# Two-layer graph attention on one core: one and two of 16 row gathers staged ahead in the softmaxes, other hand-overs in the first gather, deeper z rings

## Chip, cores, metric

One Trainium2 chip, one core of it. The metric is the device time in microseconds of one execution. PE is TensorE, DVE VectorE, ACT ScalarE, POOL GpSimd, SP SyncE.

## What is computed

x has 6250 nodes of 256 features; 200,000 edges, sorted by destination. The kernel adds to x the sum of a two-layer graph attention and a global attention, and to that a mixture of eight small networks ("experts"). The part that the change touches:

```python
def gat_layer(x, W, a_l, a_r, b, src, dst, num_nodes):
    z = (x @ W).reshape(num_nodes, heads, d)
    el, er = einsum('nhd,hd->nh', z, a_l), einsum('nhd,hd->nh', z, a_r)
    e = leaky_relu(el[src] + er[dst], 0.2)
    m = segment_max(e, dst)
    ex = exp(e - m[dst])
    s = segment_sum(ex, dst)
    return segment_sum(z[src] * (ex / s[dst])[:, :, None], dst) + b
h = relu(gat_layer(layernorm(x), W1, ...))   # 2 heads of 128
out = gat_layer(h, W2, ...)                  # 1 head of 256
```

Beside it runs a linear attention with 8 heads: queries, keys and values from layernorm(x), products of key features summed over all nodes with the values (first gather stage), and each node's query features times these sums (second gather stage).

## The kernel before

The stages follow one another with a barrier between them; every engine has its own instruction list in each, and semaphores order them.

**First stage** (`first_stage`). Loads edges and x, sets out the edges in steps of 128 so that each step holds edges into one block of 128 nodes (1612 steps, rounded to 101 turns of 16 = 1616). GpSimd gathers index rows: 26 to lay out the edges (L264), then 50 rows in five groups of ten (L269), and group g + 2 waits (`s_u`) until VectorE has counted group g (L444, L445). ScalarE and PE normalise and project 50 tiles of x (`normalised`, `transposed`, `z_out`; `turn`, `project`); z goes through two buffers `zs` and is stored to `ztab` by SyncE (L314). On SyncE's queue the stores that zero `er1` and `er2`, and one store of all x to `xtab` (6.4 MB, L308), stand ahead of the z stores.

**Softmax** (`edge_softmax`, once for each layer). Part one: the source term el[src] of all edges, in 101 units of 16 steps. VectorE compares the broadcast source numbers (`l_lo`, 512 KB a unit, SyncE, L657) with each partition's own, which gives `pick` (L726), PE multiplies (L675, L678; it also takes rows `l_far`, loaded by ScalarE's queue, L633), VectorE takes the maximum (L731). Both kinds of loads have four slots. GpSimd scatters the destination terms (50, L618) and gathers the start of each partition (L622). Part two: VectorE scans over [128, 1664] f32 tiles for the segment maximum (L801, L815), then the exponent on ScalarE. GpSimd and SyncE have nothing in it.

**Gather stages** (`gather_and_sum`, `gather_and_mix`). For each step GpSimd gathers 128 rows of z (128 KB) by the edges' sources from `ztab` into a ring of 16 buffers `G` (`gather_rows`, L890; indices for 32 steps are copied by L881), ScalarE scales them by ex (L978, L1282) into `GS`, PE multiplies with a one-hot of the destinations (L1024, L1350) into one of three banks `ps` (two in the second), VectorE adds to `acc` (L1117, L1426). VectorE makes the one-hots for 8 steps at a time (L874). A tile is 32 steps. Into it each engine's list weaves the other attention by step number n. First gather: x normalised at n = 4 on ScalarE, transposed by PE at 9, moved by ScalarE at 12, projected by PE at 14 and 17, taken by VectorE at 15 and 18, norms at 19, 20, root on ScalarE at 23, keys at 26 to 31; in the next tile VectorE makes the key features of head h at n = 4h + 1 (L157) and PE sums them at n = 4h + 3 (L1034), the side sums at 6 (L1042). `acc` is [128, 50, 258] f32, and free of contents that are still needed in both softmaxes.

**Second projection** (`second_projection`). 50 tiles from `acc`: VectorE (`hidden`, L1489, L1493), PE (`turn` L1518, `project` L1525), ScalarE (`transposed` L1544, `z_out` L1549), VectorE (`terms`, L1497), in loops over pairs of tiles, z through two buffers.

`gated` is a wait that goes with an increment of a counter of its own. After the second gather come the experts (`experts`), which the change doesn't touch.

## Time and profile before

| | us |
|---|---|
| runs | 6188.66, 6186.13, 6193.89 (median 6188.66) |
| profiled execution, its own time | 6194.51 |
| its span, first to last instruction | 6192.8 |
| busy PE / VectorE / ScalarE / GpSimd | 5052.3 / 3648.0 / 2807.0 / 3294.8 |
| mean granted clock of TensorE | 0.937 |

How to read it: the span is one profiled execution, the time around it some 2 us more. Busy shares are means over stages with different limits, so the stages have to be taken one by one: 0 to 184 us first stage, to 505 part one of the first softmax, to 587 its scans, to 2647 the first gather, to 2757 the second projection, to 2981 and 3026 the second softmax, to 5058 the second gather, and the experts to the end. The clock is in parts of 2.4 GHz.

### The profile page before, as it was taken

The numbers are of one execution on the slowest core, as the hardware profiler recorded it, in microseconds if no ns is written. First come the engines' busy times: TensorE is split into PE (matmuls) and PEld (weight loads), VectorE is DVE, ScalarE is ACT, GpSimd is POOL, SyncE is SP. The second block draws the span as 40 slices with busy tenths as digits, with TensorE's granted clock in tenths as the row PEclk, the third lists the DMA queues.
The fourth block names the chain that finished last, engine by engine and source line by source line (L and its number), as shares of the span: only waits on it lengthen the run. The fifth ranks groups of instructions, "written<-read, shape, count | busy, mean of one in ns | idle before, by whom it ended". The sixth has DMA issues, their size and how long they took to land. (4 is left out here: it accounts for less than half of the span.)

```text
span 6192.8 us, 139785 instructions
## 1 busy us (share of the span) xinstructions
PE 5052.3 (82%) x33189; PEld 3603.0 (58%) x33189; DVE 3648.0 (59%) x7430; ACT 2807.0 (45%) x6867; POOL 3294.8 (53%) x3539
## 2 busy tenths in 40 slices
PE   5794777777787777759588888888888879999999
PEld 3693444434444444338466666666566648888888
DVE  5788677676766767648766556665555644222222
ACT  4001555555555555520255555555555534444443
POOL 4401777777777777712377777777777740000000
PEclk8896999999999999989799999999999979999999
DMA  6651333333333333338333433333333350000000
GB/s 214 142 182 65 105 110 109 110 111 111 110 109 110 110 110 110 108 73 274 109 115 114 115 113 114 115 114 114 115 115 113 114 156 5 7 5 7 5 7 6
DMA packets 291871, 627.78 MB, mean 101 GB/s; under 512 B 80805, under 2 KB 159267, under 8 KB 291688
## 3 DMA queue, kind: packets, MB, share of 16 engines
q0 software_dynamic: 160832, 428.90, 24.3%
q1 hardware_dynamic: 116660, 195.13, 9.6%
q10 hardware_dynamic: 14328, 3.14, 0.7%
q8 instruction: 23, 0.38, 0.0%
q14 instruction: 28, 0.23, 0.0%
HBM read 582.03 MB, written 44.88 MB: 101 GB/s over the span
## 5 line engine op out<-in xcount | busy, mean ns | idle before, releaser
L890 POOL DMA_INDIRECT g_row<-ztab,g_idx x1616 | 1544.6, 956 | 487.3 <-issue 428.0
L890 POOL DMA_INDIRECT w_row<-ztab,w_idx x1616 | 1531.1, 947 | 486.5 <-issue 428.6
L1350 PE MATMUL w_ps<-w_scaled,w_onehot 128*128 128x257 f32 x3232 | 1128.2, 441 | 348.6 <-ACT w_scaled L1282 232.9
L978 ACT ACTIVATE g_scaled<-g_row,ex 128x128 f32<-128x128 f32 x3232 | 1086.4, 393 | 663.7 <-DMA g_row<-ztab,g_idx 634.3
L1282 ACT ACTIVATE w_scaled<-w_row,ex 128x256 f32<-128x256 f32 x1616 | 812.9, 508 | 861.0 <-DMA w_row<-ztab,w_idx 856.4
L1024 PE MATMUL g_ps<-g_scaled,g_onehot 128*128 128x258 f32 x3232 | 1012.9, 427 | 213.8 <-DVE acc L1117 100.4
L1426 DVE TENSOR_TENSOR acc<-acc,w_ps 128x257 f32 x1616 | 682.2, 422 | 762.9 <-PE w_ps L1350 678.4
L1024 PEld LDWEIGHTS g_ps<-g_scaled,g_onehot 128*128 128x128 f32 x3232 | 594.3, 203 | 779.4 <-ACT g_scaled L978 437.1
L1117 DVE TENSOR_TENSOR acc<-acc,g_ps 128x258 f32 x1616 | 683.7, 423 | 564.5 <-PE g_ps L1024 377.7
L1350 PEld LDWEIGHTS w_ps<-w_scaled,w_onehot 128*128 128x128 f32 x3232 | 531.3, 203 | 676.6 <-ACT w_scaled L1282 541.9
L1034 PE MATMUL g_pK<-g_KF,g_vpad 128*33 128x512 f32 (+2 forms) x800 | 458.1, 658 | 217.8 <-DVE g_KF L157 216.3
L1729 DVE SCALAR_TENSOR_TENSOR acc<-f_pY,f_wt,acc 128x256 f32 (+1 forms) x392 | 172.1, 480 | 787.1 <-PE f_pY L1880 786.7
L1805 ACT ACTIVATE f_h<-f_pH,f_add,f_mul 128x256 f32<-128x256 f32 (+1 forms) x800 | 404.7, 557 | 465.6 <-PE f_pH L1859 464.9
L1337 PEld LDWEIGHTS w_qY<-KVS,w_QT 128*128 128x128 f32 x3136 | 397.8, 191 | 25.3 <-ACT w_QT L1302 12.7
L1337 PE MATMUL w_qY<-KVS,w_QT 128*128 128x33 f32 x3136 | 385.4, 267 | 0.0
L1859 PE MATMUL f_pH<-f_h,f_w 128*128 128x256 f32 (+1 forms) x1600 | 375.2, 377 | 2.9 <-ACT f_h L1805 2.3
L1859 PE MATMUL f_pH<-f_xT,f_w 128*128 128x256 f32 (+1 forms) x1600 | 375.0, 378 | 0.9 <-issue 0.9
L1880 PE MATMUL f_pY<-f_wo,f_h 128*128 128x256 f32 x1568 | 373.8, 381 | 0.4 <-ACT f_h L1805 0.4
L1859 PEld LDWEIGHTS f_pH<-f_xT,f_w 128*128 128x128 f32 x1600 | 302.3, 191 | 42.0 <-issue 1.2
L1859 PEld LDWEIGHTS f_pH<-f_h,f_w 128*128 128x128 f32 x1600 | 296.0, 190 | 46.8 <-issue 9.4
L1880 PEld LDWEIGHTS f_pY<-f_wo,f_h 128*128 128x128 f32 x1568 | 293.4, 190 | 46.6 <-issue 9.0
L1323 PE MATMUL w_qT<-ident,w_QF 128*128 128x128 f32 x1764 | 285.7, 287 | 9.8 <-DVE w_QF L157 9.2
(432 smaller groups left out, 6389.7 us busy)
## 6 DMA issues: line engine op xcount, KB each, us to landing
l_loa<-src_lo_d SPq DMA_DIRECT2D x101, 512.0 KB
l_lob<-src_lo_d SPq DMA_DIRECT2D x101, 512.0 KB
g_row<-ztab,g_idx POOLq DMA_INDIRECT x1616
w_row<-ztab,w_idx POOLq DMA_INDIRECT x1616
xtab<-acc SPq DMA_DIRECT2D x1, 6400.0 KB, 22.4
ztab<-zs SPq DMA_DIRECT2D x50, 128.0 KB, 1.8
g_x<-xtab SPq DMA_DIRECT2D x50, 128.0 KB
ztab<-z_zs SPq DMA_DIRECT2D x50, 128.0 KB
```

The source lines that it names most:

```text
L890: pool.indirect_dma_start(G[n][:, :], None, ztab, bass.IndirectOffsetOnAxis(ap=idx[:, slot, first + n:first + n + 1], axis=0)).then_inc(s_ ...
L978: ins = act.activation(GS[:, m, h * w:h * w + w], G[m][:, h * w:h * w + w], ACT.Copy, scale=T["ex"][:, bass.ds(at + n, 1), h])
L1024: pe.matmul(ps[n % NB][:, :], OH[:, m, :], GS[:, m, :], start=True, stop=True).then_inc(s_mm, 1)
L1034: pe.matmul(pK[h % BANKS][0:rows, :], values, KF[:, h % KEPT * MAIN:(h % KEPT + 1) * MAIN], start=False, stop=False, skip_group_check=True ...
L1117: dve.tensor_tensor(to, to, ps[n % NB][:, :], ALU.add).then_inc(s_add, 1)
L1282: act.activation(GS[:, m, 0:C], G[m][:, :], ACT.Copy, scale=T["ex"][:, bass.ds(at + n, 1), 0]).then_inc(s_gs, 1)
L1337: mm = pe.matmul(flat[:, h * V1:(h + nh) * V1], QT[:, g % 3, c % 4, :], rhs, start=False, stop=c == CH - 1, skip_group_check=True)
L1350: pe.matmul(ps[n % NB][:, :], OH[:, m, :], GS[:, m, :], start=True, stop=True).then_inc(s_mm, 1)
L1426: dve.tensor_tensor(to, to, ps[n % NB][:, :], ALU.add).then_inc(s_add, 1)
L1805: ins = act.activation(h[:, e % 2, c, 0:tiles * P], p[e % 2][:, c, 0:tiles * P], ACT.Relu, bias=add[:, layer, k:k + 1], scale=mul[:, layer ...
L1859: mm = pe.matmul(p[e % 2][:, m, 0:tiles * P], w[:, e, c, m * P:m * P + P], h_of(c), start=c == 0, stop=c == 1)
L1880: mm = pe.matmul(pY[e % 2][:, u, :], h2[:, e % 2, c, u * P:u * P + P], wo[:, e, c, :], start=c == 0, stop=c == 1)
```

## The change

- Of each 16 steps, steps 7 and 15 (first gather) and step 15 (second) are no longer gathered by GpSimd in the gather stage. Their rows (202 and 101 steps) are gathered in the softmax into `acc`, in chunks of 8 steps with a ring of 6 chunks, and stored to a table `rows` in DRAM: 18 and 9 chunks (144 and 72 steps) in part one, stored by ScalarE's queue every 3.75 and 6 units from unit 29 and 41 on, and the other 58 and 29 steps in part two, stored by SyncE. In the gather stages SyncE loads them from `rows` into `G`.
- First gather: the woven work is at other steps. x is normalised at n = 18 of the tile before, transposed at 25, moved at 4, projected at 6 and 11, taken at 7 and 12, norms at 14, 15, root at 30, keys at 27 to 31; features still at 4h + 1, their sums at 4h + 5 (the last at n = 1 of the tile after), the side sums at 19.
- First stage: z ring of 6, the loops over tiles written out, the stores of er and x (in five parts) put between z stores; the first two counts of VectorE moved forward, the marking of segment ends moved ahead of the other three.
- Second projection: z ring of 10, loops written out, waits without `gated`. The loop of ScalarE's loads in the softmax is written out too.

```diff
+CHUNK = 8
+CHUNKS = 6
+AHEAD = {"a": ((7, 15), 29, 30, 18), "b": ((15,), 41, 48, 9)}
+
+
+def staged_steps(L):
+
+    return [t * 16 + n for t in range(TURNS) for n in AHEAD[L][0]]
...
+        zs = [z_near[:, n, :] for n in range(2)] + [spare[:, n * C:(n + 1) * C] for n in range(ZS - 2)]
...
-                sp.wait_ge(s_zero, 1)
-                sp.dma_start(D["er1"].rearrange("(p c) h -> p (c h)", c=COLS), zero[:, :]).then_inc(s_ez, 16)
-                for h in range(2):
-                    half = D["er2"][h * P * COLS // 2:(h + 1) * P * COLS // 2, :]
-                    sp.dma_start(half.rearrange("(p c) h -> p (c h)", c=COLS // 2), zero[:, :]).then_inc(s_ez, 16)
+                sp.wait_ge(s_zero, 2)
...
-                for n in range(parts):
-                    sp.wait_ge(s_x[n], 32 if n == parts - 1 else 16)
-                sp.dma_start(xtab[0:NT * P, :].rearrange("(k p) c -> p k c", p=P), X[:, :, :]).then_inc(s_x0, 16)
-                sp.dma_start(qtab[TOK * P:(TOK + 1) * P, :], X[:, NT - 1, :]).then_inc(s_x0, 16)
-                with sp.Fori(0, PAIRS) as i:
-                    for u in range(2):
-
-                        sp.wait_ge(s_zc, i * 2 + (u + 3))
-                        sp.dma_start(ztab[bass.ds(i * (2 * P) + u * P, P), :], zs[:, u, :]).then_inc(s_zd[u], 16)
...
+                for j in range(NT):
+                    sp.wait_ge(s_zc, j + 1)
+                    sp.dma_start(ztab[j * P:(j + 1) * P, :], zs[j % ZS]).then_inc(s_zd[j % ZS], 16)
+                    if j == 3:
+                        sp.wait_ge(s_zero, 1)
+                        sp.dma_start(D["er1"].rearrange("(p c) h -> p (c h)", c=COLS), zero[:, :]).then_inc(s_ez, 16)
+                    if j in (7, 11):
...
+                    if j in range(19, 19 + 6 * parts, 6):
+                        n = (j - 19) // 6
+                        sp.wait_ge(s_x[n], 32 if n == parts - 1 else 16)
+                        sp.dma_start(xtab[n * K * P:(n + 1) * K * P, :].rearrange("(k p) c -> p k c", p=P), X[:, n * K:(n + 1) * K, :]).then_inc(s_x0, 16)
+                        if n == parts - 1:
+                            sp.dma_start(qtab[TOK * P:(TOK + 1) * P, :], X[:, NT - 1, :]).then_inc(s_x0, 16)
...
+                def count(g, J):
+                    cut = slice(g * NG, g * NG + NG)
+                    dve.wait_ge(s_gr[g % 2], 16 * NG * (g // 2 + 1))
+                    for op, to in ((ALU.is_lt, less), (ALU.is_equal, equal)):
+                        ch.link(dve.tensor_tensor(J, GR[g % 2][:, :, :], bcast(T["node"][:, cut], P), op))
+                        ch.link(dve.tensor_reduce(to[:, cut], J, AX_X, ALU.add))
+                    dve.sem_inc(s_u, 1)
+
+                count(0, J[0])
...
+                count(1, J[0])
+                ch.link(dve.tensor_tensor(T["ends"][:, :], dx[:, 2:2 + COLS], dx[:, 1:1 + COLS], ALU.not_equal))
+                ch.link(dve.tensor_scalar(T["ends"][:, :], T["ends"][:, :], -BIG, None, ALU.mult))
+                ch.link(dve.tensor_reduce(T["chain"][:, 1:2], T["ends"][:, :], AX_X, ALU.add))
...
+                for g in range(2, NT // NG):
+                    count(g, J[1])
...
+                    if j >= 2:
+                        pe.wait_ge(s_elr, j - 1)
+                        pe.wait_ge(s_zc, j - 1)
...
+                    act.copy(elr[:, j, :], pZ[j % 2][:, C:C + 4]).then_inc(s_elr, 1)
+                    if j >= ZS:
+                        act.wait_ge(s_zd[j % ZS], j // ZS * 16)
+                    act.copy(zs[j % ZS], pZ[j % 2][:, 0:C]).then_inc(s_zc, 1)
...
+        s_ahead, s_away = [S(*[f"l_{name}{n}" for n in range(CHUNKS)]) for name in ("ahead", "away")]
+        steps = staged_steps(L)
+        chunks = [steps[k:k + CHUNK] for k in range(0, len(steps), CHUNK)]
+        _, begin, pace, first = AHEAD[L]
+
+        def gather_ahead(pool, numbers):
+            for k in numbers:
+                if k >= CHUNKS:
+                    pool.wait_ge(s_away[k % CHUNKS], k // CHUNKS * 16)
+                for j, at in enumerate(chunks[k]):
+                    pool.indirect_dma_start(acc[:, k % CHUNKS * CHUNK + j, 0:C], None, ztab, bass.IndirectOffsetOnAxis(
+                        ap=T["src_of"][:, at:at + 1], axis=0)).then_inc(s_ahead[k % CHUNKS], 16)
+
+        def store_rows(eng, k):
+            size, at = len(chunks[k]), k % CHUNKS * CHUNK
+            eng.wait_ge(s_ahead[k % CHUNKS], (k // CHUNKS * CHUNK + size) * 16)
+            eng.dma_start(D["rows" + L][k * CHUNK * P:(k * CHUNK + size) * P, :].rearrange("(j p) c -> p j c", p=P),
+                          acc[:, at:at + size, 0:C]).then_inc(s_away[k % CHUNKS], 16)
...
+                    gather_ahead(pool, range(first))
...
+                    away = {begin + pace * k // 8: k for k in range(first)}
+                    for u in range(UNITS):
+                        load_far(u)
+                        if u in away:
+                            store_rows(act, away[u])
+                    for u, k in away.items():
+                        if u >= UNITS:
+                            store_rows(act, k)
...
+                @block.gpsimd
+                def _(pool):
+                    gather_ahead(pool, range(first, len(chunks)))
+
+                @block.sync
+                def _(sp):
+                    for k in range(first, len(chunks)):
+                        store_rows(sp, k)
+                    for n in range(CHUNKS):
+                        sp.wait_ge(s_away[n], (len(chunks) - n + CHUNKS - 1) // CHUNKS * 16)
...
+            if n not in AHEAD[L][0]:
+                pool.indirect_dma_start(G[n][:, :], None, ztab, bass.IndirectOffsetOnAxis(
+                    ap=idx[:, slot, first + n:first + n + 1], axis=0)).then_inc(s_row[n], 16)
...
+def load_rows(sp, gated, rows, G, s_gs, s_row, i, n, L):
+
+    places = AHEAD[L][0]
+    each = 2 * len(places)
+    at = bass.ds(i * (each * P) + (n // RING * len(places) + places.index(n % RING)) * P, P)
+    gated(sp, "sp", s_gs, i * ROUND + (n + 1))
+    sp.dma_start(G[n % RING][:, :], rows[at, :]).then_inc(s_row[n % RING], 16)
...
+                def tile(i):
                     sp.wait_ge(s_xs, i + 1)
                     sp.dma_start(xk[:, :], xtab[bass.ds(i * P + P, P), :]).then_inc(s_xl, 16)
+                    for n in AHEAD[L][0]:
+                        load(i, n + RING)
+                    for n in AHEAD[L][0]:
+                        load(i + 1, n)
                     sp.wait_ge(s_qn, i + 1)
                     sp.dma_start(qtab[bass.ds(i * P, P), :], qn[:, :]).then_inc(s_qs, 16)
...
+                act.wait_ge(s_xl, 16)
+                act.activation(xs[:, :], xk[:, :], ACT.Identity, scale=rs[:, 0:1], bias=shift[:, 0:1]).then_inc(s_xs, 1)
...
-                        if n == 12:
-                            act.wait_ge(s_t, i + 2)
+                            act.wait_ge(s_t, i + 1)
                             gated(act, "act", s_q, i * 2 + 2)
                             act.copy(xT[:, :, :], pT[:, :, :]).then_inc(s_xt, 1)
...
+                        if n == 18:
+                            act.wait_ge(s_xl, i * 16 + 32)
+                            gated(act, "act", s_t, i + 1)
+                            act.activation(xs[:, :], xk[:, :], ACT.Identity, scale=rs[:, bass.ds(i + 1, 1)],
+                                           bias=shift[:, bass.ds(i + 1, 1)]).then_inc(s_xs, 1)
+                        if n == 30:
                             act.wait_ge(s_n2, i + 1)
...
+                def tile_sums(i, n, projected):
+
+                    if n == 1:
+                        last_sums(i)
+                    if n == 5:
...
-                    if n % 4 == 3:
-                        key_sums(i, n // 4)
...
+                    if n % 4 == 1 and n > 1:
+                        key_sums(i, n // 4 - 1)
+                    if n == 19:
+                        gated(pe, "pe", s_kf, i * 9 + 11)
+                        gated(pe, "pe", s_qv, i * 2 + (2 + projected))
                         side_sums()
...
                 with pe.Fori(0, TOK) as i:
...
-                        tile_sums(i, n)
...
+                        if n == 25:
+                            pe.wait_ge(s_xs, i + 2)
                             gated(pe, "pe", s_sum, i + 2)
...
+                            turn()
+                        if n == 6:
...
-                        if n == 17:
+                        if n == 11:
...
-                    if n == 0:
+                    if n == 2:
...
-                    if n == 7:
+                    if n == 20:
...
-                    if n == 15:
+                    if n == 7:
...
-                    if n == 18:
+                    if n == 12:
...
-                    if n == 19:
+                    if n == 14:
...
-                    if n == 20:
+                    if n == 15:
...
-                    if n == 26:
+                    if n == 27:
...
-                    if n == 27:
+                    if n == 28:
...
-                        gated(dve, "dve", s_kf, i * 9 + 9)
+                        gated(dve, "dve", s_kf, i * 9 + 18)
...
+                    load(i, 31)
                     sp.wait_ge(s_f16, i + 2)
...
+                    load(i + 1, 15)
...
+        xs, xT, zs = t("z_xs", [P, 2, C]), t("z_xT", [P, 2, 2, P]), t("z_zs", [P, Z2, C])
...
+                for j in range(NT):
+                    sp.wait_ge(s_zc, j + 1)
+                    sp.dma_start(ztab[j * P:(j + 1) * P, :], zs[:, j % Z2, :]).then_inc(s_zd[j % Z2], 16)
...
+                for j in range(NT - 2):
+                    hidden(j + 2)
+                    terms(j)
+                terms(NT - 2)
+                terms(NT - 1)
```

## Rows read from the trace of the kernel before

**Rows 1.** windows: busy us (xcount) of engines, clock, DMA share, GB/s
```profile
186.00:504.00 318.00, 297.76 (x6464) 293.94 (x6464) 257.59 (x230) 0.00 (x0) 52.73 (x50) 0.96 0.59 175
...
588.00:2645.00 2057.00, 1619.46 (x5342) 841.55 (x5342) 1445.34 (x3289) 1134.76 (x3381) 1557.05 (x1666) 0.94 0.38 109
...
2760.00:2977.00 217.00, 176.96 (x6375) 170.77 (x6375) 172.86 (x223) 0.00 (x0) 52.97 (x51) 0.94 0.85 253
...
3027.00:5058.00 2031.00, 1676.00 (x8912) 1231.18 (x8912) 1220.17 (x2462) 1086.04 (x2251) 1542.06 (x1666) 0.94 0.40 114
...
1600.00:1800.00 200.00, 161.21 (x524) 83.09 (x525) 140.14 (x320) 114.63 (x333) 152.40 (x164) 0.93 0.38 111
...
4000.00:4200.00 200.00, 165.86 (x899) 123.31 (x899) 119.68 (x245) 109.03 (x225) 151.96 (x166) 0.96 0.40 114
```

**Rows 2.** page, part 5: busy, mean ns | idle before and its releaser
```profile
L890 POOL DMA_INDIRECT g_row<-ztab,g_idx x1616 | 1544.6, 956 | 487.3 <-issue 428.0
...
L978 ACT ACTIVATE g_scaled<-g_row,ex 128x128 f32<-128x128 f32 x3232 | 1086.4, 393 | 663.7 <-DMA g_row<-ztab,g_idx 634.3
...
L1034 PE MATMUL g_pK<-g_KF,g_vpad 128*33 128x512 f32 (+2 forms) x800 | 458.1, 658 | 217.8 <-DVE g_KF L157 216.3
```

**Rows 3.** tiles g_row and w_row: ns min/median/max, first and last start
```profile
L890 POOL DMA_INDIRECT g_row<-ztab,g_idx x1616: 942/946/1485, 588.8 to 2638.4; - x180
...
L890 POOL DMA_INDIRECT w_row<-ztab,w_idx x1616: 942/946/1061, 3027.5 to 5054.3; - x180
```

**Rows 4.** timeline, POOL near 1436: start, us, instruction [idle <-releaser]
```profile
1435.52 0.22 POOL L881 COPY g_idx<-src_of 128x32 int32 x1
1435.90 1.37 POOL L890 DMA_INDIRECT g_row<-ztab,g_idx  x1 [0.16 <-POOL g_idx L881]
```

**Rows 5.** timeline, DVE, first gather's start: steps 0 and 32
```profile
610.25 0.42 DVE L1117 TENSOR_TENSOR acc<-acc,g_ps 128x258 f32 x1 [0.88 <-PE g_ps L1024]
...
649.98 0.42 DVE L1117 TENSOR_TENSOR acc<-acc,g_ps 128x258 f32 x1
```

**Rows 6.** timeline, DVE, second gather's start: steps 0 and 31
```profile
3043.86 0.42 DVE L1426 TENSOR_TENSOR acc<-acc,w_ps 128x257 f32 x1 [1.26 <-PE w_ps L1350]
...
3078.74 0.42 DVE L1426 TENSOR_TENSOR acc<-acc,w_ps 128x257 f32 x1 [0.33 <-PE w_ps L1350]
```

**Rows 7.** groups by line in window 186 to 504: the scatters
```profile
L618 POOL DMA_INDIRECT er<-elr,first_edge x49 | 52.2, 1065 | 14.9 <-issue 14.9
```

**Rows 8.** DMA view, 50 to 80 us in 40 slices: rate of each
```profile
GB/s 253 172 119 6 100 326 336 341 328 321 366 355 356 371 366 370 371 371 359 371 375 369 359 384 363 373 370 369 362 369 367 329 363 378 318 161 29 206 210 3
```

**Rows 9.** timelines, DVE and POOL, first stage near 88
```profile
87.95 1.89 DVE L418 SCALAR_TENSOR_TENSOR e_b<-starts 128x1664 bf16<-128x1664 f32 x1
...
88.46 2.20 POOL L269 DMA_INDIRECT r_g<-dst_f,row_tile  x1 [0.30 <-issue]
```

**Rows 10.** timelines, DVE and POOL, ends of the scan stage
```profile
505.84 3.69 DVE L801 TENSOR_TENSOR_SCAN l_P10a<-same,l_inita,l_erca 128x1664 f32<-128x1664 f32 x1 [0.54 <-PEq L614]
...
587.50 0.20 POOL L881 COPY g_idx<-src_of 128x32 int32<-128x32 int32 x1 [333.84 <-POOLq L83]
```

**Rows 11.** timelines, POOL, DVE and ACT, first stage
```profile
126.99 2.13 POOL L269 DMA_INDIRECT ex<-dst_f,row_tile  x1 [25.10 <-DVEq L446]
...
107.34 0.60 DVE L425 CAST src_of<-e_pp 128x256 int32<-128x256 f32 x1 [17.20 <-PE e_pp L503]
...
180.34 1.89 DVE L456 TENSOR_REDUCE chain<-ends 128x1 f32<-128x1664 f32 x1
...
76.31 0.37 ACT L552 COPY zs<-p_Z 128x256 f32<-128x256 f32 x1 [26.85 <-DMA ztab<-zs]
...
163.68 0.37 ACT L580 COPY wproj<-p_w 128x256 f32<-128x256 f32 x1 [0.78 <-PE p_w L514]
```

**Rows 12.** timeline, DVE, second projection: two pair starts
```profile
2669.84 0.61 DVE L1489 SCALAR_TENSOR_TENSOR z_xs<-acc,small,gat_bias 128x128 f32<-128x128 f32 x2 [0.70 <-issue]
...
2673.67 0.61 DVE L1489 SCALAR_TENSOR_TENSOR z_xs<-acc,small,gat_bias 128x128 f32<-128x128 f32 x2 [0.70 <-issue]
```

268 lines of the change are left out of this document (119 added, 149 removed).

## Prediction, made before the changed kernel was run

> **What bounds the kernel now.** I read the stages first [rows 1]. Two of eight hold two thirds of the span: the first gather (588 to 2645 us, 2057 us) and the second (3027 to 5058, 2031 us). PE is the busiest engine in both, at 79 and 83%, yet the groups of the page say who is waited for [rows 2]: GpSimd issues 1616 indirect gathers in each, 956 ns long in the first, with another 0.30 us of issue behind each, and ScalarE's scaling sat idle 634 us of the first stage until such a row landed. First and last start of the gathers [rows 3] give a tile of 32 steps: (2638.4 - 588.8) / 1615 x 32 = 40.6 us, and 40.2 in the second stage. 32 x 1.25 = 40.0 of it is one gather right behind the other, the rest an index copy per tile and the longer gather after it, 1.37 us [rows 4]. GpSimd sets the pace, and a gather taken off it is worth 1.25 us, as long as nobody else needs more than what is left.
>
> Who comes next is read where rows are no limit: at a stage's start, when GpSimd has run ahead while VectorE still clears its sums. In the first gather the step-0 addition is at 610.25 us and step 32's at 649.98 [rows 5]: 39.7 us for a tile with rows in store, hardly below GpSimd's 40.6. In the second, 31 steps take 34.9 us [rows 6], so 36.0 a tile. In steady state a tile of the first has 32.7 us of PE and 28.4 of VectorE, of the second 33.2 and 24 (200-us windows over 40.6 and 40.1 us [rows 1]). The 39.7 is therefore no engine's work but the hand-overs between them: PE waited 216 us for VectorE's key features [rows 2], 4.3 us a tile.
>
> **The change, part by part**, against the profiled execution (6194.5 us, span 6192.8; the median of the runs, 6188.7, is 5.8 lower, which I take off at the end).
>
> (1) First gather. Steps 7 and 15 of every 16 leave GpSimd: 202 gathers x 1.25 = 252 us. They come as 128-KB loads by SyncE, which waits for the freed slot 16 steps ahead; its order (next x tile, slots 23 and 31, then 7 and 15 of the next tile, then the query store) has every wait reached in the order of the steps, so they are hidden by some 17 us of lead. GpSimd's tile becomes 40.6 - 5.0 = 35.6 us. The new hand-overs put a feature four steps ahead of its sum, not two, start the transposes a tile early and give the root 15 steps: 39.7 - 4.3 = 35.4, the same as GpSimd's. Two equal limits meet badly, so I take 36.0: (40.6 - 36.0) x 50.5 tiles = **-229**. Ends: -252, and -43 where 39.7 stays.
>
> (2) Second gather. 101 gathers x 1.25 = 126. GpSimd's tile, 37.7, stays above the consumers' 36.0, and the order of work is unchanged: **-122**, ends -100 and -126.
>
> (3) Staging while PE finds the source terms (186 to 504 and 2760 to 2977 us). 144 and 72 gathers follow the 50 scatters. These took 1065 ns + 0.30 [rows 7], so 144 x 1.37 = 197 us from 253 ends at 450, before that stage's end at 501; 72 x 1.37 = 99 ends in the second near 2927, before 2977. The one-row gather of the initial terms now waits behind them on GpSimd's queue, and only the next stage needs it. ScalarE's queue gets 18 and 9 stores of 1 MB, ahead of the next row loads of PE's operands: PE has them four units early, so there are about 3 x 2.9 = 8.6 us (5.9 in the second) to hide a store. What rests is the DMA engines. The first stage moves 175 GB/s x 318 us = 55.7 MB [rows 1], nearly all in the 294 us that PE is at work, 189 GB/s. It gets 288 transfers of 131 KB, 37.7 MB. For some 130 us loads, gathers (131 KB per 1.37 us) and stores (1.05 MB per 10.8 us) want 189 + 96 + 97 = 382 GB/s together. The second moves 253 x 217 = 54.9 MB and 18.9 more, 73.8 MB in the 197 us that it is at work, 375 GB/s. The highest rate that the trace holds for long is 363 to 375, in the big x store [rows 8]. At 368 the first lacks 130 x 14 / 368 = 5 us, the second needs 73.8 / 0.368 = 201 us, +4, and its first 48 gathers come in one bunch at 1.37 us, before any store, on top of what is its densest load: 10 more. I take **+5** and **+14**; ends 0 and +25, 0 and +40 (at 330 GB/s the second would need 224, +27).
>
> The Trainium skill, "DMA: Bandwidth & Descriptors" (Specifications), puts a core's HBM share at about 358 GB/s. By it, as an estimate, the second would need 73.8 / 0.358 = 206 us, +9, and the first nothing; the trace went slightly above it.
>
> (4) Staging under the scans. 58 gathers are left for 505 to 587 us. Free of VectorE they need 58 x 1.25 = 73 us, a landing and a last store, and just fit. But GpSimd isn't free there. In the first stage a gather that starts at 88.46 us, while VectorE is at a 1.89 us operation with both inputs in SBUF, takes 2.20 instead of 0.94 us [rows 9]: it ends 0.82 us after the operation. After such an operation exactly one gather gets through. In this stage VectorE runs scans of 3.69 us from 505.84 on [rows 10], ten in all, and ten operations of 1.89 us. Counting one gather for each of the 20, and one per 1.25 us for copies out of PSUM and the short row work between (about 14), 34 are through when VectorE is done at 580. The other 24 x 1.25 = 30 us, then landing, last store and barrier (6 us), give 617 in place of 587.5 [rows 10]: **+29**. In the second stage 17 of 29 are through at 3019; 12 x 1.25 + 8 gives 3042 for 3026: **+16**. No row shows a gather beside a scan; the low ends are 0, the high ones 35 and 18. I take the nearest row, an operation with the same two kinds of inputs.
>
> The Trainium skill, "SBUF — State Buffer" (Who interferes with whom), says that a VectorE instruction with two SBUF inputs contends with a GpSimd instruction that reads SBUF, and the second to start waits; the pair at 88 us agrees. It speaks against this part of the change.
>
> (5) First stage. It ends with VectorE at 182.2 us [rows 11], after GpSimd had stood 25.1 us for VectorE to free a group of rows. The first group's count now lies in VectorE's idle time from 90 to 107 us, and 4.8 us of work leave its end: its chain comes out near 155. ScalarE is next: its last copy ends at 164.0 [rows 11]. It stood 26.9 us for a z slot behind the 6.4-MB store, but then waited for VectorE's statistics anyway; I give it 6 us: 158. Over 182.2 + 2 that is **-22**; ends -12 (only the tail work and ScalarE unmoved) and -26. The zeroing stores of er and the x store now lie between z stores; their first user, VectorE near 110 us, comes after them.
>
> (6) Second projection. A pair of tiles takes 3.83 us, of which 0.70 us is VectorE's issue at the loop's start [rows 12], against 0.20 within. Unrolled, (0.70 - 0.20) x 24 = **-12**; ends -6 and -16. The ring of ten adds nothing: the pair's chain runs over VectorE, PE and ScalarE.
>
> Sum (A): -229 - 122 + 5 + 14 + 29 + 16 - 22 - 12 = -321. 6194.5 - 321 = 5873.5, less 5.8: **5868 us**. The expert stage doesn't change.
>
> **The rivals.** (B) Scans don't hold GpSimd up: 45 us less, 5823. For it: no row pairs the two. Against: [rows 9]. (C) The hand-overs stay the bound: a first-gather tile takes 38.0 us, halfway to the old 39.7, as VectorE and PE meet over three banks only: 2.0 x 50.5 = 101 more, 5969. For it: [rows 5]. Against: the waits for features make 4.3 us of it. (D) DMA contention in (3) costs 48, not 19: 5897. For it: 375 to 382 GB/s are wanted where [rows 8] show some 368. (E) The other side: the stores on ScalarE's queue hold back the row loads behind them, and PE stands. It takes 321 / 27 = 12 us of PE idle per store, so a store of 20 us, 52 GB/s; from 8.6 us on it costs anything. Against: the stretch of the big x store ran at seven times that [rows 8]. About 6195 and up. (F) SyncE's row loads come late, so that a step waits for them and nothing is won in the gathers: 6188.7 + 64 - 34 = 6219.
>
> **How the numbers follow.** Chances: A 0.44 at 5868, B 0.20, C 0.20, D 0.12, E 0.02, F 0.01, 0.01 for no change. C's cases spread from 37.0 to 39.7 us, so half of them lie above 5975; B's with the best ends of (1) and (3) reach below 5800. I leave these out: 5800 to 5975. About 0.2%, 12 us, is what a measurement can tell. Faster 0.96, same 0.01, slower 0.03.
>
> **What would show it.** First gather: gathers 1.25 us apart with none of VectorE's tile waits growing; if GpSimd waits for ScalarE often, C. Scan stage: gathers of 2 to 4 us ending 0.8 to 1 us after a scan, and the index copy of the gather near 617 less 22 us; if they take 0.95 us and the stage keeps 82 us, B. Source-term stage: PE's 2.88 us per unit in the first; waits of PE for loads in the second. VectorE's last operation of the first stage near 160. I am wrong most if a tile of the first gather isn't within 35.5 to 37 us.

## The result: 13 us where 321 were forecast

| | before | after |
|---|---|---|
| median of 8 runs, us | 6189.56 (6185.1 to 6194.0) | 6176.5 (6168.3 to 6181.49) |
| ratio | | 0.9977, 95% interval 0.9967 to 0.9988 |
| span of the profiled execution | 6192.8 | 6178.4 |
| mean granted clock of TensorE | 0.937 | 0.918 |

The forecast was 5868 us, 5800 to 5975. Where it went, by stage. A stage runs here from its first characteristic instruction to that of the next: SyncE's first load of `l_lo`, VectorE's first scan, GpSimd's first copy of indices, VectorE's last addition. The tile views of the two kernels give them; of before those that [rows 10] don't have:

```profile
L657 SPq DMA_DIRECT2D l_loa<-src_lo_d x96: 332/333/2892, 188.9 to 474.0; - x96
```

```profile
L1117 DVE TENSOR_TENSOR acc<-acc,g_ps x1616: 409/424/429, 610.3 to 2646.7; 128x258 f32 x180
L1426 DVE TENSOR_TENSOR acc<-acc,w_ps x1616: 408/423/427, 3043.9 to 5061.9; 128x257 f32 x180
```

```profile
L657 SPq DMA_DIRECT2D l_lob<-src_lo_d x96: 332/333/2649, 2763.7 to 2958.1; - x96
```

And after:

```profile
L694 SPq DMA_DIRECT2D l_loa<-src_lo_d x96: 332/333/2678, 168.3 to 472.8; - x96
```

```profile
L849 DVE TENSOR_TENSOR_SCAN l_P10a<-same,l_inita,l_erca x1: 3684/3684/3684, 504.6 to 504.6; 128x1664 f32<-128x1664 f32 x1
```

```profile
L929 POOL COPY g_idx<-src_of x51: 208/219/226, 620.3 to 2652.7; 128x32 int32 x50, 128x32 int32<-128x32 int32 x1
```

```profile
L1208 DVE TENSOR_TENSOR acc<-acc,g_ps x1616: 412/423/427, 643.1 to 2710.6; 128x258 f32 x180
L1528 DVE TENSOR_TENSOR acc<-acc,w_ps x1616: 407/423/426, 3152.1 to 5049.9; 128x257 f32 x180
```

```profile
L694 SPq DMA_DIRECT2D l_lob<-src_lo_d x96: 332/333/3422, 2804.5 to 3046.7; - x96
```

With the first scan of the second softmax (2982.0 and 3073.7) and the first index copy of the second gather (3026.3 and 3134.8):

| stage | before | after | change | forecast |
|---|---|---|---|---|
| first stage | 188.9 | 168.3 | -20.6 | -22 |
| source terms a | 316.9 | 336.3 | +19.4 | +5 |
| scans a | 81.7 | 115.7 | +34.0 | +29 |
| first gather | 2059.2 | 2090.3 | **+31.1** | **-229** |
| second projection, with its edges | 117.0 | 93.9 | -23.1 | -12 |
| source terms b | 218.3 | 269.2 | **+50.9** | **+14** |
| scans b | 44.3 | 61.1 | +16.8 | +16 |
| second gather | 2035.6 | 1915.1 | -120.5 | -122 |
| experts | 1130.9 | 1128.5 | -2.4 | 0 |

The sum is -14.4, where -321 was forecast. Of the 307 us between, 260 lie in one stage, the first gather, and 37 in one other. A tile of 32 steps, from the first to the last addition (2067.5 x 32 / 1615), takes 40.97 us, 40.35 before (2036.4 x 32 / 1615): slower, although GpSimd has 202 gathers fewer in it.

The windows of after, which answer to [rows 1] (busy us of PE, its weight loads, VectorE, ScalarE, GpSimd, each with its count; granted clock, DMA share, GB/s):

```profile
170.00:504.00 334.00, 300.11 (x6464) 295.41 (x6464) 256.60 (x218) 0.00 (x0) 198.63 (x190) 0.96 0.88 280
...
622.00:2708.00 2086.00, 1737.36 (x5344) 907.35 (x5344) 1443.94 (x3288) 1010.25 (x3380) 1353.32 (x1464) 0.87 0.38 108
2806.00:3073.00 267.00, 187.03 (x6464) 179.72 (x6464) 171.58 (x211) 0.00 (x0) 124.73 (x119) 0.89 0.88 276
...
3136.00:5048.00 1912.00, 1581.09 (x8913) 1233.89 (x8914) 1221.73 (x2463) 1028.45 (x2253) 1445.54 (x1565) 0.97 0.42 121
```

GpSimd is down to 65% of the first gather (1353 of 2086 us), and PE is busier than before with the same matmuls: 1737 us, not 1619. The clock column says why, 0.87 for 0.94: taken as a mean of the two levels, 26% of the stage ran at 1.2 GHz, not 12%. The groups of the page, for [rows 2], first one of before that isn't shown there:

```profile
L1024 PE MATMUL g_ps<-g_scaled,g_onehot 128*128 128x258 f32 x3232 | 1012.9, 427 | 213.8 <-DVE acc L1117 100.4
```

```profile
L939 POOL DMA_INDIRECT g_row<-ztab,g_idx x1414 | 1342.9, 950 | 723.1 <-issue 416.7
...
L1051 ACT ACTIVATE g_scaled<-g_row,ex 128x128 f32<-128x128 f32 x3232 | 981.8, 388 | 1068.4 <-PE g_ps L1099 1059.9
L1099 PE MATMUL g_ps<-g_scaled,g_onehot 128*128 128x258 f32 x3232 | 1101.6, 452 | 339.0 <-DVE acc L1208 218.9
...
L1109 PE MATMUL g_pK<-g_KF,g_vpad 128*66 128x512 f32 (+2 forms) x700 | 388.0, 639 | 3.4 <-DVEq L1218 2.9
```

Two things that the forecast counted on did happen: ScalarE waits for rows no longer (634 us before), and PE hardly waits for key features (3 us, 216 before). But ScalarE now stands 1060 us for PE, and PE 219 us for VectorE's additions (100 before). The waits of the steady stretch, 1000 to 2400 us (us in total, times, longest):

```profile
ACT g_scaled L1051 <- PE g_ps L1099: 721.0, 137, 8.6
...
DVE acc L1208 <- PE g_ps L1099: 267.7, 318, 3.5
...
PE g_ps L1099 <- DVE acc L1208: 151.4, 200, 1.9
```

The longest waits of VectorE and PE for each other recur in each tile at one place. VectorE and PE there, steps 13 to 20 (start, us, instruction, idle before it and its releaser):

```profile
1600.23 0.68 DVE L168 TENSOR_TENSOR g_KF<-g_KF,g_numbers 128x512 f32<-128x512 f32 x1
...
1601.16 0.69 DVE L1243 TENSOR_TENSOR g_sqk<-g_qkv 128x512 f32<-128x512 f32 x1
...
1602.96 0.68 DVE L1245 TENSOR_REDUCE g_nrm<-g_sqk 128x16 f32<-128x512 f32 x1
...
1603.99 1.23 DVE L922 TENSOR_TENSOR g_onehot<-g_numbers,dst_of 128x1024 f32<-128x1024 f32 x1
...
1605.21 0.98 DVE L1208 TENSOR_TENSOR acc<-acc,g_ps 128x258 f32 x2
1606.11 0.68 DVE L168 TENSOR_TENSOR g_KF<-g_KF,g_numbers 128x512 f32<-128x512 f32 x1
...
1611.44 0.42 DVE L1208 TENSOR_TENSOR acc<-acc,g_ps 128x258 f32 x1 [3.53 <-PE g_ps L1099]
```

```profile
1603.32 0.70 PE L1099 MATMUL g_ps<-g_scaled,g_onehot 128*128 128x258 f32 x2 [0.24 <-DVE acc L1208]
1605.93 1.22 PE L1099 MATMUL g_ps<-g_scaled,g_onehot 128*128 128x258 f32 x2 [1.92 <-DVE acc L1208]
1606.95 3.08 PE L1117 MATMUL g_pQ<-g_KF,g_vpad 128*66 128x64 f32 x16
1609.96 2.09 PE L1099 MATMUL g_ps<-g_scaled,g_onehot 128*128 128x258 f32 x4
```

```profile
1602.00:1604.00 2.00, 1.76 (x6) 0.44 (x3) 1.32 (x5) 2.00 (x8) 1.70 (x2) 1.00 0.42 111
1604.00:1606.00 2.00, 0.09 (x2) 0.07 (x1) 1.86 (x5) 2.00 (x8) 1.39 (x3) 0.98 0.26 86
1606.00:1608.00 2.00, 2.00 (x8) 1.38 (x8) 1.58 (x4) 0.01 (x1) 1.58 (x2) 0.50 0.53 174
...
1610.00:1612.00 2.00, 2.00 (x6) 1.52 (x6) 0.56 (x2) 0.00 (x0) 1.39 (x3) 0.50 0.38 113
1612.00:1614.00 2.00, 2.00 (x7) 1.05 (x6) 1.22 (x3) 0.00 (x0) 1.70 (x2) 0.81 0.42 111
```

VectorE has key features (step 13), squares (14), norms (15), a one-hot for eight steps (16) and features again (17), 4.6 us of work beside its additions. PE has three banks for its sums, so it can be three steps ahead of the additions at most: it stands 1.92 us before step 19. Then the clock is at half its level, 1.2 GHz, for some 6 us, the 16 small side sums take 3.08 us, and VectorE stands 3.53 us for PE in its turn. In some tiles the clock falls a second time, after a wait of 1.27 us near the tile's end (it ends at 1581.62 us in the tile before).

### The profile page after: what moved, and what is told of

The parts are those of the page before. It is cut to its first block and busy times, and to the rows that moved or that the text cites. A ratio compares the mean times of both kernels' runs of the same rounds, so it can differ in the third digit from the quotient of the medians.

```text
span 6178.4 us, 138632 instructions
## 1 busy us (share of the span) xinstructions
PE 5071.9 (82%) x33193; PEld 3674.6 (59%) x33193; DVE 3650.0 (59%) x7430; ACT 2622.9 (42%) x6868; POOL 3358.4 (54%) x3539
## 5 line engine op out<-in xcount | busy, mean ns | idle before, releaser
L939 POOL DMA_INDIRECT g_row<-ztab,g_idx x1414 | 1342.9, 950 | 723.1 <-issue 416.7
L939 POOL DMA_INDIRECT w_row<-ztab,w_idx x1515 | 1434.6, 947 | 461.8 <-issue 421.7
L1051 ACT ACTIVATE g_scaled<-g_row,ex 128x128 f32<-128x128 f32 x3232 | 981.8, 388 | 1068.4 <-PE g_ps L1099 1059.9
L1099 PE MATMUL g_ps<-g_scaled,g_onehot 128*128 128x258 f32 x3232 | 1101.6, 452 | 339.0 <-DVE acc L1208 218.9
L1452 PE MATMUL w_ps<-w_scaled,w_onehot 128*128 128x257 f32 x3232 | 1052.6, 424 | 339.9 <-DVE acc L1528 186.0
L1384 ACT ACTIVATE w_scaled<-w_row,ex 128x256 f32<-128x256 f32 x1616 | 748.8, 504 | 275.7 <-DMA w_row<-ztab,w_idx 268.6
L621 POOL DMA_INDIRECT acc<-ztab,src_of x303 | 358.3, 1183 | 278.4 <-POOLq L650 180.6
L1404 ACT COPY w_QT<-w_qT 128x512 f32<-128x512 f32 x441 | 256.8, 582 | 409.4 <-PE w_qT L1425 405.0
L1109 PE MATMUL g_pK<-g_KF,g_vpad 128*66 128x512 f32 (+2 forms) x700 | 388.0, 639 | 3.4 <-DVEq L1218 2.9
```

The costliest lines, as they stand in the source:

```text
L939: pool.indirect_dma_start(G[n][:, :], None, ztab, bass.IndirectOffsetOnAxis(ap=idx[:, slot, first + n:first + n + 1], axis=0)).then_inc(s_ ...
L1051: ins = act.activation(GS[:, m, h * w:h * w + w], G[m][:, h * w:h * w + w], ACT.Copy, scale=T["ex"][:, bass.ds(at + n, 1), h])
L1099: pe.matmul(ps[n % NB][:, :], OH[:, m, :], GS[:, m, :], start=True, stop=True).then_inc(s_mm, 1)
L1109: pe.matmul(pK[h % BANKS][0:rows, :], values, KF[:, h % KEPT * MAIN:(h % KEPT + 1) * MAIN], start=False, stop=False, skip_group_check=True ...
L1384: act.activation(GS[:, m, 0:C], G[m][:, :], ACT.Copy, scale=T["ex"][:, bass.ds(at + n, 1), 0]).then_inc(s_gs, 1)
L1452: pe.matmul(ps[n % NB][:, :], OH[:, m, :], GS[:, m, :], start=True, stop=True).then_inc(s_mm, 1)
```

## The experiments

The first four take the first gather apart, on the changed kernel. All times of stages below are read as in the table. Each kernel was run once, r12's a second time in five rounds (r15); the kernel before, run beside them, took 6183.7 to 6188.5 us.

**r1, the old hand-overs with all of the staging.**

```diff
-                        if n == 30:
+                        if n == 23:
...
-                    if n % 4 == 1 and n > 1:
-                        key_sums(i, n // 4 - 1)
+                    if n % 4 == 3:
+                        key_sums(i, n // 4)
...
-                    if n == 14:
+                    if n == 19:
```

The other pieces of the woven work go back to their old steps in the same way.

> The changed kernel with the first gather's woven work at the old steps; all staging is kept. In the changed kernel the first gather stage takes 2090 us, 41.4 us a tile. Theory H (the new hand-overs are worse than the old ones once rows are no limit): the tile comes to the 39.7 us that the old order showed with rows in store, the stage to 2005 us, the kernel to about 6095. Theory S (something of the staging, such as SyncE's row loads, slows the consumers, whatever the order): the tile stays near 41.4 and the kernel near 6176.

6132.84 us. First gather 2053.8 us, tile 40.24. The old order is 37 us better than the new one, but far from theory H's 2005: it, too, stays above the 39.7 that one tile at the stage's start had shown [rows 5].

**r2, no staging, new hand-overs.**

```diff
-AHEAD = {"a": ((7, 15), 29, 30, 18), "b": ((15,), 41, 48, 9)}
+AHEAD = {"a": ((), 29, 30, 0), "b": ((), 41, 48, 0)}
```

> The changed kernel without any staging: GpSimd gathers all 1616 rows in both gather stages; new hand-overs, z rings and first stage are kept. Theory H: the new order takes 41 us a tile even without staged rows, the first gather stage 2075 to 2090 us. Theory S: the first gather is GpSimd-bound again at 40.6 us a tile, 2057 us, since nothing is loaded by SyncE. In both, the softmax stages fall back to 318 + 82 and 217 + 45 us, the second gather to 2035, and the kernel comes to 6150 (S) or 6170 to 6185 (H).

6173.76 us: nearly the time of the changed kernel, without any staging. The windows of both, r1 and r2, over the first gather:

```profile
618.00:2668.00 2050.00, 1619.58 (x5341) 851.33 (x5342) 1436.60 (x3289) 1026.39 (x3379) 1357.57 (x1464) 0.93 0.38 110
```

```profile
568.00:2655.00 2087.00, 1737.74 (x5348) 904.94 (x5348) 1445.18 (x3289) 1010.49 (x3380) 1557.20 (x1665) 0.87 0.38 108
```

The first gather takes 2091.0 us with all 1616 gathers on GpSimd and 2090.3 with 1414. So the new hand-overs alone made the stage 2091 us long, at the same clock of 0.87; theory S, that the staging slows the consumers, is out. The softmax stages give the price of the staging: 316.0, 82.2, 211.8 and 44.3 us without it.

**r3, PE kept busy where it stood.**

```diff
                         tile_sums(i, n, 2)
+                        for _ in range({18: 3, 31: 2, 0: 1}.get(n, 0)):
+                            pe.matmul(pK[0][0:V1, 0:C], vpad[:, 0, 0:V1], wqkv[:, 0, 0:C], start=False, stop=False, skip_group_check=True)
```

> The changed kernel with six more matmuls in each tile of the first gather, of 256 columns, with weights that are zero, so that they add nothing: three behind step 18, two behind 31, one behind 0, where PE stands idle for VectorE. Theory K (VectorE's features, squares, norms and one-hots around steps 13 to 17 starve PE for some 2 us, the granted clock falls to 1.2 GHz for it, and PE then works at half speed for some 10 us of each tile, which costs 5): the mean clock of the stage rises from 0.87 to over 0.93 and the tile falls from 41.4 to 37 to 39 us, the stage to 1870 to 1970, though PE has 3.1 us more to do. Theory V (VectorE's late hand-overs cost by themselves, the clock only follows): the tile stays at 41 us or grows by up to 2.

6030.25 us. First gather 1950.1 us, tile 38.18:

```profile
618.00:2560.00 1942.00, 1684.87 (x5926) 830.53 (x5926) 1440.60 (x3283) 1009.87 (x3380) 1348.87 (x1463) 0.99 0.41 116
```

```profile
L1153 PE MATMUL g_pK<-wqkv,g_vpad 128*33 128x256 f32 x588 | 155.0, 386 | 0.0
```

PE has 300 matmuls more to do, some 155 us of work, and the stage is 140 us shorter. The clock is at 0.99, and PE's other matmuls take 1530 us (1684.87 - 155.0) for 1737. This is what shows the clock to be a cause: no work and no hand-over was taken away. (The expectations give tiles as the stage by 50.5, ends included: 41.4 for 40.97.) The Trainium skill, "TensorE: Matmul & The Clock Gate" (A second HAM failure mode: psum-queue depth-cycling), describes a case like it: in a kernel that goes round PSUM banks, PE idles for moments between groups of matmuls often enough that its clock swings between the two levels, and throughput is lost. The trace agrees, with 1.92 us before step 19 and about 26% of the stage at 1.2 GHz.

**r4, VectorE's bunch spread.**

```diff
-                    if n == 20:
+                    if n == 22:
...
-                    if n == 14:
+                    if n == 18:
...
-                    if n == 15:
+                    if n == 19:
```

In this order: the addition of the side sums, the squares, the norms.

> The changed kernel with VectorE's squares and norms of the projected tile at steps 18 and 19, not 14 and 15, and the side sums' addition at 22, not 20, so that the busiest five steps ahead of and with the one-hot at 16 lose 1.8 us. Theory K and theory V both expect PE's 1.9-us idle before step 19 to shrink; K expects the clock to stay up and the tile to fall by more than the 1.9 us that PE stood there, to 36.5 to 38.5 us; V expects about 39.5; theory S no change.

6006.29 us. First gather 1922.8 us, tile 37.65, in K's range; the clock rises to 0.94, not to its full level.

**r5, both**, r4 with the filler only behind steps 31 (two matmuls) and 0 (one).

> The kernel of r4 (norms at 18 and 19; first gather stage 1923 us, 37.6 a tile, mean clock 0.94 there) with three of the matmuls with zero weights in each tile: two behind step 31, one behind 0, where PE stands 1.3 us for VectorE and the clock still falls in most tiles. Theory K: the clock stays above 0.98, and the 4 us of each tile in which PE works at 1.2 GHz give back 2 us less the 0.3 or so by which the filler exceeds the gap: tile 36.2, stage 1855, kernel 5940. Theory V: no gain, or 1.5 us a tile lost to the filler, stage 1923 to 2000.

5978.65 us. First gather 1901.3 us, tile 37.22, clock 0.99. The gain over r4 is 21 us, not 68. With the clock up, what is left is waits between engines: over 1400 us, 91.8 of PE for ScalarE, 84.6 of PE for VectorE, and 96.1 of ScalarE at its root for the norms, which r4 had moved four steps towards it. The two mends overlap: against the changed kernel, the spread order alone brings 168 us, the filler alone 140, both 189.

The next three are on the softmax stages.

**r6, stores of staged rows issued by GpSimd**, on r4.

```diff
-                    gather_ahead(pool, range(first))
+                    for k in range(first):
+                        gather_ahead(pool, [k])
+                        if k:
+                            store_rows(pool, k - 1, s_soft)
+                    store_rows(pool, first - 1, s_soft)
...
-                    away = {begin + pace * k // 8: k for k in range(first)}
+                    away = {}
```

> The kernel of r4 with the stores of staged rows in the source-term stages issued by GpSimd, each behind the gathers of the chunk after it, not by ScalarE in front of the row loads of PE's operands. In r4 these stages take 336 and 264.5 us; without any staging 316 and 212 (r2). Theory Q (the 1-MB stores on ScalarE's queue hold back the 4-KB row loads that PE waits for): the waits of PE for l_far, 61.6 us in the second softmax of the changed kernel, fall below 10, the second stage to 225 to 240 us, the first to 325 to 335. Theory B (the DMA engines are full, whoever issues): both stay within 5 us, since the bytes are the same.

5971.08 us. The first source-term stage falls from 335.9 to 316.5, what it takes without staging; the second from 264.5 to 248.2. Neither is in theory Q's range, which had less for the first and more for the second. In the changed kernel a store stands in ScalarE's queue at 2901.32, and PE's wait that ends at 2921.78 is for the row load behind it:

```profile
2901.32 0.46 ACTq L627 DMA_DIRECT2D rows_b<-acc  x1
2903.16 24.59 ACTq L670 DMA_DIRECT2D l_farb<-far  x12
```

```profile
2921.78 0.22 PE L712 MATMUL l_b0b<-l_pushb,l_farb 128*128 128x50 bf16 x1 [12.23 <-DMA l_farb<-far]
```

```profile
PE l_b0b L712 <- DMA l_farb<-far: 61.6, 6, 28.3
```

Of the 61.6 us one wait of 28.3 is the stage's start, which every run has (25.8 in r6, the only one there). So the stores on ScalarE's queue cost 19 us in the first softmax and 16 in the second. It isn't shown that their order in the queue is all of it: in r6 they are also issued closer together (the nine of the second softmax within 94 us, 135 in r4), and the trace has their data in packets of about 4 KB, not 1 KB. r7, below, leaves the queue and the packets as they are. The Trainium skill, "DMA: Bandwidth & Descriptors" (Issuing engines are not separate DMA queues), says that transfers run on the same 16 engines whoever issues them, and that issuing from several only saves the time of issuing. For the bytes the runs agree: the second stage stays 36 us above its 211.8. For a small load that PE waits for they don't: here, moving the stores was worth 16 to 19 us.

What the 36 us are, r6's windows show, first the second stage of before, then r6's two stages, each in the stretch with gathers and stores:

```profile
2800.00:2960.00 160.00, 147.32 (x5391) 142.29 (x5387) 140.22 (x170) 0.00 (x0) 22.23 (x20) 1.00 0.82 280
```

```profile
267.00:447.00 180.00, 179.85 (x3932) 177.45 (x3930) 152.88 (x123) 0.00 (x0) 139.43 (x136) 1.00 1.01 361
2696.00:2796.00 100.00, 66.55 (x2368) 62.55 (x2368) 61.34 (x74) 0.00 (x0) 71.93 (x70) 1.00 1.01 375
```

In the first, the DMA engines are full at 361 GB/s and PE is busy all the time: nothing is lost. In the second they carry 375 GB/s and it isn't enough: PE does 2368 matmuls in 100 us, where it did 3369 in as long before (5391 in 160 us), which is 30 us lost in this stretch alone.

**r7, the stores in four pieces each**, still on ScalarE's queue.

```diff
+                            pending += [(away[u], j) for j in range(0, CHUNK, 2)]
+                        for _ in range(2 if L == "a" else 1):
+                            if pending:
+                                store_part(act, *pending.pop(0))
```

> The kernel of r4 with each 1-MB store of the source-term stages cut into four of 256 KB, which ScalarE issues behind successive row loads, two behind each in the first softmax, one in the second. Theory Q: a row load waits for 256 or 512 KB instead of 1 MB, so most of PE's waits for l_far go, second stage 225 to 245 us. Theory B: 264 us as before.

5990.55 us; stages 330.0 and 255.8, the second above Q's range. That is half of r6's gain in the second and a third in the first. The queue is still ScalarE's, so the size of what stands ahead of a row load matters by itself.

**r8, gathers moved from under the scans**, on r4, to stand behind those of the initial terms.

```diff
+                    gather_ahead(pool, range(first, min(first + CHUNKS, len(chunks))))
...
-                    gather_ahead(pool, range(first, len(chunks)))
+                    gather_ahead(pool, range(first + CHUNKS, len(chunks)))
```

> The kernel of r4 with 48 of the 58 gathers of the first scan stage, and all 29 of the second, moved ahead into the source-term stages, into the six chunks of the ring behind the last store there; their stores stay under the scans. In r4 the scan stages take 115.3 and 61.1 us, without staging 82.2 and 44.3. Theory A (a gather waits out every scan and operation with two SBUF inputs, 33 get through in 75 us and the other 25 are a tail): the scan stages fall back to 82 to 86 and 44 to 46 us. The source-term stages grow by the 6.3 and 3.8 MB more, at some 350 GB/s, less what fits into idle DMA time: 0 to 18 and 5 to 15 us. Kernel 5965 to 5990. Against it: were the scan stages long because of the stores and not the gathers, they would stay above 100 and 55.

5967.13 us. The scan stages are 82.2 and 44.3 us, exactly as without staging, though all of their stores are still there. The source-term stages: 335.1 (0 more) and 278.3 (14 more). GpSimd in the changed kernel's scans:

```profile
505.26 3.82 POOL L621 DMA_INDIRECT acc<-ztab,src_of  x1 [79.03 <-POOLq L650]
...
529.68 3.35 POOL L621 DMA_INDIRECT acc<-ztab,src_of  x1 [0.30 <-issue]
...
535.84 4.23 POOL L621 DMA_INDIRECT acc<-ztab,src_of  x1 [0.30 <-issue]
...
580.18 0.95 POOL L621 DMA_INDIRECT acc<-ztab,src_of  x1 [0.30 <-issue]
...
610.19 0.95 POOL L621 DMA_INDIRECT acc<-ztab,src_of  x1 [0.30 <-issue]
```

A gather takes 3.35 to 4.23 us where it meets a scan, 1.5 to 1.7 beside the 1.89-us operations, 0.95 elsewhere. 33 start before 580, and a tail of 25 follows, 1.25 us each.

**r9, all mends together.** r6 and r8 with r5's filler.

> The mends of r5, r6 and r8 in one kernel: norms at 18 and 19, three matmuls with zero weights per tile, the stores of the source-term stages issued by GpSimd, and up to six chunks more gathered there, whose stores stay under the scans. From r6 (5971 us): filler -22, scan stages -33 and -17, the source-term stages longer by the rows moved into them, 0 to 10 and 14. If the mechanisms are independent, 5914 us (5905 to 5925). If GpSimd, which now issues the stores too, or the DMA engines can't take both, the source-term stages grow by 20 or more each and the kernel stays above 5930.

5934.81 us, 21 above the sum of the parts. The first source-term stage is 350.4 us, 15 longer than in r4. PE's last matmul of the stage is at 485 us, but GpSimd, with 192 gathers and 18 stores, issues its last gather at 510, and VectorE's first scan stands 30.5 us for the stage to end:

```profile
L858 DVE TENSOR_TENSOR_SCAN l_P10a<-same,l_inita,l_erca x1: 3683/3683/3683, 517.7 to 517.7; 128x1664 f32<-128x1664 f32 x1
...
  PEq L654: 30.5, 1
```

**r10, another spread**, on r9: squares at 10, norms at 14, the side sums' addition at 20 as in the changed kernel, the values' copy at 3, their sum at 4.

> As r9, but VectorE's squares of the projected tile at step 10 and the norms at 14 (in r9 at 18 and 19), the values' copy at 3 and their sum at 4 (in r9 at 2 and 3). In r5, ScalarE stands 2.8 us a tile at its root, behind step 30, for the norms of step 19, and PE then 92 us of 1400 for ScalarE. If that wait is what is left, the tile falls from 37.2 to about 36 us, the first gather stage from 1901 to 1850, the kernel by 50. If the bunch of VectorE's work near step 16 comes back with the norms at 14, the tile rises to 38 or more.

6029.63 us. First gather 1994.2 us at a clock of 0.98, tile 39.06. The order costs by itself, without a low clock. But the waits don't show the bunch of the changed kernel: over 1400 us, PE waits 93.7 us for VectorE's additions, hardly more than r9's 83.7 (151.4 in the changed kernel), while VectorE waits 211.5 us for PE, for 96.8.

**r11, both z rings of two**, on the changed kernel.

```diff
-ZS = 6
+ZS = 2
-Z2 = 10
+Z2 = 2
```

> The changed kernel with both z rings cut back to two buffers; the loops stay written out and the stores stay between each other. Second projection, 73.5 us in the changed kernel, 97.7 before: if the gain is all of the unrolled loops, as the prediction has it, it stays within 2 us of 73.5; if the ring did it, it goes back to 85 to 98. First stage, whose end the prediction puts down to VectorE's moved counts: within 3 us of 168.3 if so; if the ring matters, 5 to 15 us later, since ScalarE's copies wait for the slots again.

6190.78 us. From the first `hidden` to the last store of z, the second projection takes 75.2 us, for 73.5 in the changed kernel and 97.7 before: the loops did it. The first stage ends 13 us later (181.1 for 168.3), with ScalarE's last copy, at 174.2, now behind VectorE, which is done at 163.0:

```profile
174.19 0.37 ACT L597 COPY wproj<-p_w 128x256 f32<-128x256 f32 x1 [0.78 <-PE p_w L535]
```

**r12, the best mix.** r9 with only three chunks moved forward in the first softmax.

> As r9, but only three chunks (24 gathers), not six, moved ahead in the first softmax; the other 34 stay under the scans. In r9 the first source-term stage was 350 us, with PE at work at 2.9 us a unit to the end: GpSimd, with 192 gathers, 18 stores and 50 scatters, ended last. With 24 gathers fewer, 32 us less, it should end with PE, 317 to 322 us. In the scans 33 gathers get through in 75 us (as in the changed kernel), so the 34 end within 1 or 2 us of VectorE and the stage takes 84 to 90. Sum: 5935 - 30 + 5 = 5910. If GpSimd's time under the scans is longer than that count, the stage is above 92 and nothing is won.

5905.62 us, for 5910 expected: first source terms 319.7, scans 85.0, both in their ranges.

**r13, squares at 14, norms at 18**, on r12.

> As r12, but VectorE squares at 14 and reduces to norms at 18 (r12: 18 and 19). ScalarE, which waits 2.8 us a tile at its root for the norms, would get them one step earlier, and the three steps 16, 17 and 18 carry one-hot, features and norms without the squares. If that wait or the bunch holds what is left, the first gather stage falls from 1901 to 1870 to 1885. If distance between hand-overs isn't what is left, it stays at 1901; if squares at 14 bring the bunch back, it rises above 1920.

5909.3 us, first gather 1903.8: no difference. Over 1400 us, ScalarE's wait at the root fell (71.0 us for 98.6), VectorE's for PE rose (132.4 for 95.4).

**r14, r10 with the values' copy back at 2**, on r12.

> As r12, but squares at 10, norms at 14, the side sums' addition at 20, and the values' copy at 2 as in the changed kernel: r10 with the copy put back. r10's stage took 1994 us. If the copy at 3 was the cause (PE waited for it 1.0 us before step 5's key sums), the stage comes to 1901 or less; if the squares and norms at 10 and 14 are the cause, it stays at 1960 to 1994; with half of it from each, 1945.

5972.2 us, first gather 1968.6. Of the 94 us between r10 and r12, 26 come from the values' copy, one step later and so one step nearer to the key sums that need it; 68 from the place of squares, norms and side sums. What carries the 68 stays open: PE's wait for additions is the same as in r12 (82.6 us for 83.4 over 1400), and VectorE's for PE is twice as long (196.2 for 95.4).

**r15, r12 timed in five rounds.**

> The kernel of r12 again, timed in five rounds: 5906 us, as in its one run, within 0.3%, so a ratio of 0.954 to 0.956 to the kernel before. A first gather of 1900 us, a second of 1914.

5910.2 us (5906.56 to 5911.99) for 6186.15 before; ratio 0.9553, 95% interval 0.954 to 0.9566.

**r16, the mended hand-overs without staging.**

> The changed kernel without any staging, but with the mended hand-overs of r5 (norms at 18 and 19, three matmuls with zero weights a tile). If the staged rows are what the mended consumers feed on, the first gather goes back to GpSimd's 40.6 us a tile, 2057 to 2062 us, and the second to 2036; with 316, 212, 82 and 44 us in the softmaxes the kernel comes to 6140. If the mends gain by themselves, without staged rows, the first gather stays below 1950 and the kernel near 6020.

6136.19 us. First gather 2053.2 us, tile 40.23, with the clock at 0.99:

```profile
588.00:2600.00 2012.00, 1637.46 (x5593) 799.81 (x5592) 1423.85 (x3255) 1137.19 (x3326) 1534.56 (x1641) 0.99 0.38 110
```

GpSimd is the bound again. So in the first gather, 2059.2 us before, staging alone brings 5 us (r1), the mended hand-overs alone bring 6 (this run), and both together 158 (r5).

## Why the prediction was wrong

**(1) First gather: wrong, and nearly all of the error.** The step that failed is "39.7 - 4.3 = 35.4". It took PE's waits for key features off a tile and let nothing come in their place. Those waits went, as said (216 us to 3). But the moves had put squares and norms right ahead of the one-hot at step 16 and features on both sides. PE's waits for additions rose from 100 to 219 us, and the clock fell behind them. In sum PE's idle time in the stage did fall, by 89 us (438 to 349), but its busy time for the same matmuls rose by 118 (1619 to 1737): the clock, a term that the forecast didn't have, took more than the hand-overs gave. r2 shows that the order alone gives 2091 us; r4 takes 168 us off by spreading the bunch, r3 140 by keeping the clock up. The 39.7 itself was 0.5 too low: with rows in store, the old order took 40.2 us a tile over the whole stage (r1). Rival C named the right meeting, "VectorE and PE meet over three banks only", but held the old 39.7 for its upper end; the new order, at 41.0, was slower than that. The rows to see it in were there: the diff's step numbers, summed with the durations of the groups, give 4.6 us of VectorE's work in steps 13 to 17, where PE has three steps of cover. And the clock of the stage was 0.94 in [rows 1], a cost that nobody paid only as long as GpSimd was the slower. 36.0 as a limit wasn't reached by any kernel either; the best has 37.2. (The working of -229 has a slip: 4.6 x 50.5 is 232. It changes nothing here.)

**(2) Second gather: right** (-120.5 for -122), by the same argument: there the order of work didn't change, and [rows 6] had measured what the consumers can do. GpSimd's tile is 37.6 us, for 37.7 reckoned.

**(3) Source terms: the size missed, +70 us for +19, and for two reasons.** The rate wasn't one: the 363 to 375 GB/s of [rows 8] hold in these stages too, 361 and 375 in r6. In the first stage the text set what loads, gathers and stores want at the same time, 382 GB/s, against the rate, and forecast +5; with the stores off ScalarE's queue it is +0.5 (316.5 for 316.0). In the second it didn't. The step that failed is "73.8 / 0.368 = 201 us", which spreads the bytes over the whole stage. Gathers and stores run in some 100 us of it, where the loads alone want 280 GB/s, so with the prediction's 96 and 97 it is 473. As an estimate from these figures, 99 us x (473 - 368) / 368 gives 28 us more, and r6 shows 36 (248.2 for 211.8). The other reason is E's mechanism. It was priced as all or nothing, 12 us of PE for each store to lose the whole gain; it came as some 1 us for each of 18 stores and 2 for each of 9 (19 and 16 us, r6), since PE's cover of 8.6 us (5.9 in the second) didn't reach for all of them: the longest wait that was left was 12.23 us. D, contention at 48 us, is nearer to what came: 70, of it 35 by the stores on ScalarE's queue.

**(4) Scans: right**, 34.0 and 16.8 for 29 and 16. The count of 34 gathers through by 580 met 33. r8 shows the cause. Rival B is out.

**(5) First stage: right in its size** (-20.6 for -22), and partly in its reason: r11 shows that 13 us of it need the deeper ring, where the text gave ScalarE 6 and VectorE the rest. Both had to move. (182.2 less 158 is 24: the text doesn't say where the 2 us to its -22 come from.)

**(6) Second projection: mechanism right, size off.** The ring adds 2 us, where nothing was forecast; the unrolled pair takes 2.82 us instead of 3.83, so 1.0 us a pair and not the 0.5 that the one issue gap showed:

```profile
2741.00 0.60 DVE L1594 SCALAR_TENSOR_TENSOR z_xs<-acc,small,gat_bias 128x128 f32<-128x128 f32 x2
...
2743.82 0.60 DVE L1594 SCALAR_TENSOR_TENSOR z_xs<-acc,small,gat_bias 128x128 f32<-128x128 f32 x2
```

Rival F didn't come up: in neither gather stage does ScalarE wait for a staged row.

## What to carry to other kernels

When the bound engine is relieved, the next limit isn't an engine's busy time, and not the old order's pace less the waits that are removed: add up, step by step, what the new order asks of each engine within the cover that its buffers give, and look for the bunch. A clock below 1 on an engine that isn't the bound is a debt that falls due when it becomes the bound; filling its gaps with harmless work is a cheap test of it, and may pay by itself. For DMA, add up what is wanted in the stretch where the new transfers run, not over the whole stage, and keep large stores off the queue whose small loads an engine waits for.
